# Eight row maxima of the first attention unit taken at earlier places of the preparation

### Which function is being tuned?

```python
xn = _layernorm(x)                       # x: 32 x 256 x 128, f32
q = xn @ Wq.T                            # 8 heads of 32
kv_latent = xn @ Wkv_down.T
k, v = kv_latent @ Wk_up.T, kv_latent @ Wv_up.T
attn = softmax(einsum('bqhd,bkhd->bhqk', q, k) * 32 ** -0.5)
attention = (attn @ v) @ Wo.T
expert_idx = mod(floor(xn @ wr + br), 8) # one expert for each token
ffn = relu(xn @ W1[e] + b1[e]) @ W2[e] + b2[e]   # e = expert_idx of the token
out = x + attention + ffn
```

### Which lines change?

VectorE takes unit 0's maximum 0 between `statistics(14)` and `statistics(15)` in step 5, where it took it in step 8. Maxima 1 to 7 are taken in steps 7 to 13 instead of 8 to 14. In step 7 the maximum stands behind the low part of q.

```diff
                 if s == 5:
                     statistics(14)
+                    row_max(0, 0, 0)
                     statistics(15)
-                if s == 8:
-                    row_max(0, 0, 0)
-                if 8 <= s < 15:
-                    row_max(0, s - 7, 0)
-                if s == 15:
-                    row_max(1, 0, 1)
                 if s == 6:
                     k_low(2, 2)
                 if s == 7:
                     q_low(2, 2)
+                if 7 <= s < 14:
+                    row_max(0, s - 6, 0)
+                if s == 15:
+                    row_max(1, 0, 1)
                 if s == 8:
                     scale_bias(3)
```

### What does the profiler show before the change?

How to read it: one execution, slowest core, us unless ns; L and a number is a source line. 1 busy time by engine, 2 the same in 40 slices (tenths; PEclk the granted TensorE clock), 3 DMA queues, 4 the chain that set the end, 5 groups by cost and what they waited for, 6 DMA issues and landing times.

```text
span 492.6 us, 15095 instructions
## 1 busy us (share of the span) xinstructions
PE 450.0 (91%) x4992; PEld 319.9 (65%) x4992; DVE 415.9 (84%) x883; ACT 346.1 (70%) x861; POOL 378.3 (77%) x399
## 2 busy tenths in 40 slices
PE   1868879999989899987999999999999999999996
PEld 1556445665646556567999999985666657656654
DVE  5997987878999998876778888876898898998985
ACT  3686467777777778766777777765777587777774
POOL 5764388888888988836777777776998988988973
PEclk9985899999999999999999999999999999999999
DMA  8993823545664678698788888744455545555422
GB/s 233 355 233 96 277 72 98 124 120 120 176 194 117 177 227 251 183 263 221 233 263 264 256 257 272 235 149 119 104 139 130 151 127 132 139 135 125 106 84 85
DMA packets 82826, 86.74 MB, mean 176 GB/s; under 512 B 10608, under 2 KB 66384, under 8 KB 82768
## 3 DMA queue, kind: packets, MB, share of 16 engines
q1 hardware_dynamic: 78672, 77.60, 55.2%
q0 software_dynamic: 4096, 8.40, 6.8%
HBM read 38.61 MB, written 22.04 MB: 123 GB/s over the span
## 4 chain that ended last, share of the span: by engine, by line
PE 34%; POOL 24%; DVE 18%; issue 17%; ACT 3%; DMA 2%; POOLq 1%; SPq 0%; DVEq 0%; ACTq 0%
POOL padd L613 12%; PE psum L1277 7%; POOL xsort L631 7%; PE psum L1312 7%; DVE negm L1014 6%; PE psum L1296 5%; POOL padd L666 5%; PE psum L1354 4%; PE psum L1327 3%; PE psum L1225 2%; DVE split L938 2%; PE psum L1226 2%; PE psum L1227 2%; DVE padd L899 2%; DMA acc<-x 2%
## 5 line engine op out<-in xcount | busy, mean ns | idle before, releaser
L748 ACT ACTIVATE prob<-psum 128x512 f32<-128x512 f32 x256 | 150.1, 593 | 86.3 <-PE psum L1296 84.5
L1014 DVE TENSOR_REDUCE negm<-psum 128x2 f16<-128x512 f32 x256 | 170.2, 681 | 35.7 <-PE psum L1277 34.1
L666 POOL TENSOR_TENSOR padd<-prob 128x512 f32<-128x512 f32 x104 | 126.3, 1215 | 28.5 <-ACT prob L748 22.3
L1277 PE MATMUL psum<-stk 96*128 96x256 f16 x512 | 101.3, 280 | 13.3 <-DVE negm L1014 12.6
L613 POOL TENSOR_TENSOR padd<-xTl,padd 128x512 f16<-128x512 f32 x71 | 82.3, 1159 | 36.1 <-DVE padd L1124 36.1
L818 ACT ACTIVATE xTl<-psum,xn_all 128x128 f32<-128x128 f32 x284 | 81.1, 369 | 31.3 <-POOL padd L613 17.1
L1296 PE MATMUL psum<-stk 97*128 97x256 f16 x512 | 97.0, 273 | 2.1 <-ACT prob L748 2.1
L631 POOL DMA_INDIRECT xsort<-xn_all,pos x64 | 69.7, 1089 | 14.1 <-issue 13.7
L1277 PEld LDWEIGHTS psum<-stk 96*128 96x128 f16 x512 | 42.0, 98 | 55.1 <-DVE negm L1014 30.9
L646 POOL DMA_INDIRECT xn_all<-ysort,pos x64 | 66.0, 1032 | 13.0 <-issue 7.1
L1312 PE MATMUL psum<-prob,vt 128*32 128x256 f32 x1024 | 68.5, 385 | 0.0
(11 more groups left out here) (166 smaller groups left out, 883.4 us busy)
## 6 DMA issues: line engine op xcount, KB each, us to landing
stk<-split SPq DMA_DIRECT2D x192, 128.0 KB
xn_all<-wsplit SPq DMA_DIRECT2D x71, 258.0 KB, 4.7
xsort<-oT SPq DMA_DIRECT2D x9, 512.0 KB, 4.8
xTh<-xsort SPq DMA_DIRECT2D x18, 256.0 KB, 4.2
ysort<-xTh SPq DMA_DIRECT2D x18, 256.0 KB, 4.4
out<-acc SPq DMA_DIRECT2D x15, 256.0 KB
acc<-x SPq DMA_DIRECT2D x3, 1024.0 KB, 8.6
xn_all<-W SPq DMA_DIRECT2D x12, 256.0 KB, 4.0
```

Source lines behind the costliest of these rows:

```text
L666: nc.gpsimd.tensor_tensor(padd[:, bb, hs], prob[:, bb, hs, 0, :], prob[:, bb, hs, 1, :], ALU.add).then_inc(pool_add, 1)
L748: nc.scalar.activation(prob[:, bb, h, :, :].rearrange("p a c -> p (a c)"), bank[st_bank(u, n)], ACT.Exp, scale=SCALE).then_inc(act_exp, 1)
L1014: V.tensor_reduce(negm[:, k % 2, col:col + 2], bank[n % 2].rearrange("p (a c) -> p a c", a=2), AX.X, ALU.max, negate=True).then_inc(dve_ma ...
L1277: ins = mm(bank[n % 2][:, qc * T:(qc + 1) * T], stk[0:96, s, 1, h, t0 + qc * P:t0 + (qc + 1) * P], stk[0:96, s, 0, h, t0:t0 + T], start=Tr ...
```

### How long did it take before?

| | |
|---|---|
| median of 3 executions | 497.88 us (495.82 to 497.96) |
| the profiled execution, its own time | 494.46 us |
| the profiled execution, span | 492.6 us |
| TensorE matmul busy | 450.0 us (91%) |
| VectorE busy | 415.9 us (84%) |
| GpSimd busy | 378.3 us (77%) |
| ScalarE busy | 346.1 us (70%) |
| mean granted TensorE clock | 0.979 |

### Did it help?

New time over old: 0.996, so close to no change.

Over 20 executions each, the changed kernel took 494.29 us at the median (492.06 to 497.69), the one before 496.87 us (494.14 to 498.99): a ratio of 0.996, 95% interval 0.9941 to 0.9979, which is 1.0 to 2.9 us of 496.87. The two medians differ by 2.6 us; the ratio, which is estimated from all the executions, stands for 2.0. The profiled execution's own time is 493.38 us, its span 491.6 us (492.6 before).

What follows compares the result with a forecast made beforehand. VectorE was taken to bound the kernel where the change acts; its idle time behind the stall, 0.70 + 1.75 + some 0.2 us, made 2.65 us. So 497.88 - 2.6, about 495.3 us, range 493.2 to 497.5.

Steps and rivals of the forecast that it cites:

- VectorE bounds the stretch: VectorE, busy for all 6.00 us from 28 to 34 us, bounds; its idle time behind the stall, 2.65 us, limits the gain.
- TensorE's wait of 4.14 us for the first maximum: From 28 to 34 us, TensorE's third tile waits for the first maximum; taken earlier, TensorE resumes about 3 us sooner.
- VectorE's later waits come from TensorE's half clock: From 34 to 47 us, VectorE's waits come from TensorE's clock at 0.50, granted after its long idle stretch.
- The clock stays at 1.00 with a chance of 60%: With the stall split, TensorE's clock stays at 1.00 from 34 to 47 us (60%); nearly all 2.65 us come back.
- the case with less weight: TensorE stays at half clock from 34 to 47 us; about 1.5 us come back.
- the case that did not come: TensorE's clock stays at 1.00 from 34 to 47 us (60%); nearly all 2.65 us come back.
- The last statistics come 0.6 us later: The last statistics, and GpSimd's and ScalarE's work on them, come 0.6 us later; step 9's low part moves to about 36.5 us.
- The shift reaches the end of the program: Expert ids, ranks and GpSimd's scatters hang on this stretch's end, so the program ends 2.6 us sooner, at about 495.3 us.

### Why was the prediction right in its number and wrong in its cause?

The main cause of the gain, 2.6 us between the two medians and 2.0 us by the ratio of 0.996, is that the seven later maxima are taken one step sooner. In the kernel before, a maximum frees a PSUM bank for the next tile of scores on TensorE; behind that tile stand the transposes of the next block, then ScalarE's high part of it, then VectorE's low part. At about 42 us this round took 2.18 us, for which VectorE had 1.19 us of other work. Between 28 us and its reduction of the router's keys it waited 2.58 us in five places, four of them for such a high part and one (0.42 us) for a weight conversion that ScalarE does in the same order. With those maxima a step sooner it has two steps of work for each round, and 0.69 us of waits are left.

The stretch that is compared runs from the start of VectorE's low part in step 4 to that reduction. It took 25.02 us before and 22.70 after, 2.32 us less. With only the first maximum moved it took 24.52 us, 0.50 us less, and the whole kernel 495.74 us against 495.87. That kernel and the changed one differ only in the step of the seven, and both have TensorE's granted clock at 0.50, the 1.2 GHz level, from 34 to 47 us, so 1.82 of the 2.32 us are the seven's. With all eight maxima moved by one step and TensorE's long wait all but kept (3.56 us), the kernel took 492.59 us against 495.87 and the stretch 21.93 us, 3.09 us less, at a better clock (0.75 and 0.77). With VectorE's order left alone and TensorE's tiles issued a step later instead, the stretch was 2.22 us shorter and the kernel took 494.33 us against 496.59. Each of these stretches is read from one profiled execution; but in all four traces with the lead of a step (the changed kernel with and without extra matmuls, all eight moved by a step, the tiles moved) the reduction of the keys starts at 46.73 to 46.88 us, and in the three without it at 49.30 to 50.19, while their stretches begin at 23.93 to 24.91 and at 24.78 to 25.67 us.

Point by point:

- *VectorE bounds the stretch, and its idle time there, 2.65 us by the windows, bounds the gain.* Right in kind and a little low in size: the stretch became 2.32 us shorter, but 3.09 us where every wait went, as each wait also costs the 0.08 us by which VectorE's instructions otherwise overlap.
- *TensorE's wait of 4.14 us for the first maximum is what costs, and TensorE resuming about 3 us sooner is what gains.* This is the step that failed. The wait did go: three of 0.40, 1.07 and 1.49 us stand in its place, and TensorE's third tile of scores started 5.16 us after the start of the stretch instead of 8.92, more than 3 us sooner. But the fourth tile then waits for the second maximum. With only the first maximum moved the third tile came as early, the fourth only 0.91 us sooner than before, and 1.97 us of VectorE's waits stayed. The long wait was the most visible one, and it held up nothing that VectorE needed within it: VectorE was busy for all of 28 to 34 us. The shift of the other seven, half of the diff, was given no share of the gain at all.
- *VectorE's later waits come from TensorE's half clock.* Half right. With extra matmuls in the long wait the clock held at 0.97 from 34 to 40 us, and the two waits of that stretch, 0.21 and 0.42 us, were gone; behind the clock's fall at 40 us the other three stood as before (0.99, 0.21 and 0.76 us). The clock sets the length of the round, the order of the maxima how much work VectorE has to cover it. In the changed kernel the clock was 0.50 there as before, and the waits went by the order alone. Whether a clock of 1.00 right up to the keys would have removed them in the old order no run shows.
- *The clock stays at 1.00 with a chance of 60%, and then nearly all 2.65 us come back; at half clock about 1.5 us.* It fell to 0.50 for all of 34 to 47 us, so the case with less weight came, and its size was too small: 2.32 us. The forecast of 2.6 us less was added up from the case that did not come; that the two misses nearly cancel is luck. The medians met it (2.6 us), the ratio gives 2.0 us, and 494.29 us lies 1.0 us below the 495.3 named, because the median that the forecast started from, 497.88 us of 3 executions, was 1.0 us above that of 20.
- *The last statistics come 0.6 us later, and do no harm.* Right. ScalarE waited 1.47 us for the variance instead of 0.86, and VectorE's low part of step 9 had no wait.
- *The shift reaches the end of the program.* In line with the interval of the whole time, 1.0 to 2.9 us; the two profiled executions show only part of it. In them VectorE writes the scatter's places at 70.09 us before and at 67.17 us after, 2.92 us apart, of which 0.60 us is the start; GpSimd's first sum for the experts starts at 223.09 and 221.74 us, 1.35 us apart, and the spans differ by 1.0 us. The 1.6 us between 2.92 and 1.35 go with a second fall of the clock, shown below, which one of the two executions had and the other had not. The profiled pair thus makes the change look smaller than the medians do.

### What carries over to other kernels?

The longest wait in a timeline need not be the costly one when the engine that bounds the stretch is busy all through it; count that engine's own idle time, and follow each piece of it back round the loop that made it. Where one engine's result frees a buffer for another engine's work, and other work stands in the queue behind that, compare the length of the round with the work that the bounding engine has between giving and needing: one step more of distance, on whichever engine it is made, hides a round that a better clock would only shorten. When a diff has two parts, price each by itself, above all the one that looks like tidying up: here moving all eight maxima by one step, without the early place for the first, took 492.59 us against 495.87, no less of a gain than the whole change.

### What did the runs show of the hardware?

The seven traces, one of each kernel, have the same pause of TensorE in unit 1, behind VectorE's ranks, 2.22 or 2.23 us long. In the kernel before it is this, from the timeline of TensorE:

```profile
71.99 0.39 PE L1277 MATMUL psum<-stk 96*128 96x256 f16 x2 [2.23 <-DVE negm L1014]
...
72.53 1.07 PE L1312 MATMUL psum<-prob,vt 128*32 128x256 f32 x16
```

and in the kernel after:

```profile
69.06 0.61 PE L1276 MATMUL psum<-stk 96*128 96x256 f16 x2 [2.22 <-DVE negm L1014]
...
70.02 1.94 PE L1311 MATMUL psum<-prob,vt 128*32 128x256 f32 x16
```

The same sixteen matmuls take 1.07 us in one and 1.94 us in the other: the granted clock stayed at 1.00 (the 2.4 GHz level) through the pause in one, and in the other it was down at 0.50, the 1.2 GHz level, behind it. The cost shows on GpSimd, which then waits for an exponential that it did not wait for in the kernel before:

```profile
75.59 1.28 POOL L666 TENSOR_TENSOR padd<-prob 128x512 f32<-128x512 f32 x1 [1.83 <-ACT prob L748]
```

From the start of GpSimd's first scatter to that of its first sum for the experts (71.65 and 223.09 us before, 68.71 and 221.74 us after) it took 151.4 us in each of the three traces where the clock held (the kernel before, all eight maxima moved by a step, the kernel before with extra matmuls), 153.0, 153.1 and 152.9 us in three where it fell (the changed kernel, the first maximum alone, the changed kernel with extra matmuls), and 154.4 us where it fell for longest (the tiles moved on TensorE, which also had 0.91 from 200 to 240 us). So behind one pause, in the same place and of the same length, the same work took 1.5 to 3 us more or not, which is as much as the whole change gives, and a single profile can't price such a change. That this is a matter of chance, and not of where the maxima stand, seven traces alone don't show. But one and the same kernel varies as well: of 35 executions of the kernel before, the fastest took 492.87 us at a mean granted clock of 0.979 and the slowest 499.32 us at 0.965.

The Trainium skill, TensorE: Matmul & The Clock Gate, Part 1: The HAM clock gate, says that the chip judges TensorE's activity in a window that runs freely and doesn't start with the kernel, so that the point at which the clock changes varies from run to run. The traces fit this, though they show no window: behind a pause of 2.23 us the clock was at 1.00 in one, and behind one of 2.22 us at 0.50 in the other.
